# Leaving out the filler matmuls in the waits of norms and behind attentions in a four-layer attention kernel

## The diff under test

`KEEP_WARM` holds how many fillers `keep_warm` runs for each kind of step. The main stream's turn steps (eleven, all but the one behind the load, which returns at once) go from seven fillers to none, its six out_turn steps from two to none. The fillers for queries, up, lin_kv and lin_out stay, and so do all of `MORE_WARM`. In `keep_warm` the two waits on semaphores ahead of the loop stay in place for these steps.

```diff
@@ -51,7 +51,7 @@
 
 MORE_WARM = {"x": 6, "a0q": 3, "a0qs0": 1, "a2l": 4, "y1": 5, "ls": 4, "lct": 2, "lc": 2, "q3": 8, "a4q": 2, "a4qs0": 3,
              "a4m1/0": 4, "a5m0/3": 2, "a5m1/0": 2}
-KEEP_WARM = {"queries": 4, "turn": 7, "up": 2, "lin_kv": 2, "lin_out": 2, "out_turn": 2}
+KEEP_WARM = {"queries": 4, "turn": 0, "up": 2, "lin_kv": 2, "lin_out": 2, "out_turn": 0}
 
```

## The program it belongs to

```python
def reference(x, ctx, ...):
    # L0, L1: post-norm layers, 16 heads of 8
    h  = _layernorm(x + _mha(x, x, ...), ln1_g, ln1_b)
    h2 = _layernorm(h + _mha(h, ctx, ...), ln2_g, ln2_b)
    x  = _layernorm(h2 + relu(h2 @ ff1_w + ff1_b) @ ff2_w + ff2_b, ln3_g, ln3_b)
    ...
    # L2: linear attention, encoder on ctx, decoder on x
    x = x + layernorm(linear_attention(x @ wq, x @ wk, x @ wv) @ wm, g0, b0)
    x = x + layernorm(linear_attention(x @ wq1, src @ wk1, src @ wv1) @ wm1, g1, b1)
    x = x + layernorm(relu(x @ w1) @ w2, g2, b2)
    # L3: pre-norm attentions, then a mixture of 8 experts (top 2)
    q = _ln(x, ...);  x = x + _mha(q, q, ...)
    x = x + _mha(_ln(x, ...), _ln(ctx, ...), ...)
    return x + moe(_ln(x, ...))
```

## Baseline

| what | value |
|---|---|
| time, median of 3 runs | 256.17 us (255.79 to 257.18) |
| the profiled execution's own time | 256.69 us |
| its span, slowest core | 254.6 us (cores 252.8 to 254.6) |
| granted TensorE clock, mean of each core | 0.999 to 1.000 |
| PE busy | 232.9 us (91%), 1985 matmuls |
| DVE busy | 160.8 us (63%) |
| ACT busy | 128.2 us (50%) |
| POOL busy | 49.2 us (19%) |

### Its profile

How to read it: one execution, slowest core, us unless ns; L and a number is a source line. 1 busy time by engine, 2 the same in 40 slices (tenths; PEclk the granted TensorE clock), 3 DMA queues, 4 the chain that set the end, 5 groups by cost and what they waited for, 6 DMA issues and landing times. The chain is left out here.

```text
span 254.6 us, 5363 instructions; the slowest of 8 cores (252.8 to 254.6 us)
## 1 busy us (share of the span) xinstructions
PE 232.9 (91%) x1985; PEld 155.8 (61%) x1985; DVE 160.8 (63%) x587; ACT 128.2 (50%) x273; POOL 49.2 (19%) x130
## 2 busy tenths in 40 slices
PE   6989999799998999888988798999998899899995
PEld 2655565466575887455554565546555465599995
DVE  7589367985737965899677574578825891641111
ACT  7475834477136665155841212236872478364551
POOL 7346122111114110112204121331211020110000
PEclk9999999999999999999999999999999999999999
DMA  5222399302401105010070000002031100000000
GB/s 149 66 45 101 63 290 339 61 1 60 138 0 43 24 3 159 11 29 3 3 199 0 0 3 0 0 8 59 1 114 54 33 0 4 0 3 0 0 3 21
DMA packets 10009, 13.29 MB, mean 52 GB/s; under 512 B 1280, under 2 KB 6968, under 8 KB 9856
## 3 DMA queue, kind: packets, MB, share of 16 engines
q1 hardware_dynamic: 9552, 12.62, 17.5%
q0 software_dynamic: 288, 0.30, 0.5%
q10 hardware_dynamic: 144, 0.04, 0.1%
HBM read 10.40 MB, written 0.13 MB: 41 GB/s over the span
## 5 line engine op out<-in xcount | busy, mean ns | idle before, releaser
L1711 ACT ACTIVATE P<-ST 128x512 f32<-128x512 f32 (+1 forms) x96 | 51.5, 584 | 11.9 <-PE ST L1251 7.4
L2353 DVE TENSOR_REDUCE NEG<-SA 128x2 f32<-128x512 f32 x48 | 29.7, 679 | 1.3 <-PE SA L1199 1.1
L990 PE MATMUL SA<-max_pick,identb 128*128 128x512 bf16 x113 | 28.6, 379 | 0.0
L1848 POOL TENSOR_TENSOR RS<-MV,minus_half 128x2 f32<-128x2 f32 x15 | 10.7, 714 | 76.2 <-DVE MV L2125 76.1
L2349 DVE CUSTOM_DVE_ANT_0 HB<-SA,mask_q 128x256 f32<-128x256 f32 x64 | 22.7, 421 | 2.1 <-PE SA L1199 1.9
L1795 ACT ACTIVATE HB<-ST,COL 128x256 f32<-128x256 f32 x32 | 15.1, 474 | 12.6 <-PE ST L1381 11.7
L1199 PE MATMUL SA<-PK,PQ 128*128 128x256 bf16 (+1 forms) x96 | 16.1, 270 | 4.0 <-DVE NEG L2353 1.0
L1539 PEld LDWEIGHTS W<-EXPERT,HB 128*128 128x128 f32 x120 | 18.0, 191 | 1.4
L1539 PE MATMUL W<-EXPERT,HB 128*128 128x128 f32 x120 | 18.4, 274 | 0.0
L1381 PE MATMUL ST<-XT,EXPERT 128*128 128x256 f32 x62 | 18.4, 383 | 0.0
L1232 PE MATMUL ST<-PQ,PK 128*128 128x256 bf16 x96 | 18.3, 267 | 0.0
(11 more groups left out here) (323 smaller groups left out, 480.0 us busy)
## 6 DMA issues: line engine op xcount, KB each, us to landing
EXPERT<-in_expert_mats SPq DMA_DIRECT2D x8, 512.0 KB, 5.7
ROW<-in_rows SPq DMA_DIRECT2D x1, 1348.0 KB
MAT<-in_mats SPq DMA_DIRECT2D x2, 512.0 KB, 8.9
SQ<-Q SPq DMA_DIRECT2D x27, 32.0 KB
MAT<-in_mats SPq DMA_DIRECT2D x1, 768.0 KB, 12.5
MAT<-in_mats SPq DMA_DIRECT2D x1, 704.0 KB, 4.5
SK<-K SPq DMA_DIRECT2D x18, 32.0 KB
ROW<-in_rows SPq DMA_DIRECT2D x1, 576.0 KB, 6.3
```

The costliest lines, as they stand in the source:

```text
L990: pe.matmul(SA[0][:, :], identb[:, :], max_pick[:, :, :].rearrange("p j c -> p (j c)"), start=True, stop=True)
L1711: act.activation(P[:, *probs(st.g, st.k, 0, used)], ST[n % EXP_BANKS][:, 0:used], ACT.Exp, scale=ATTN_SCALE).then_inc(sem["prob"], 1)
L2353: ins = dve.tensor_reduce(dst, tile, AX.X, ALU.max)
```

## On the chip

The edit cost 3.7% of the run time.

| kernel | median, us | lowest to highest | ratio to the kernel before, 95% interval |
|---|---|---|---|
| before | 256.68 | 255.79 to 260.28 | |
| changed | 267.0 | 265.13 to 267.69 | 1.037 (1.0325 to 1.0414) |

The medians are of all four executions of each kernel; the ratio is of those alone that did not run in a slower state of the chip, and so it is not 267.0 over 256.68.

The account below looks back on a forecast made before the run. The prediction took VectorE and GpSimd, not TensorE, to bound the kernel where the change acts. From 256.2 us, plus 5 for clock falls and minus 0.5 direct gain, it forecast 260.5 us, range 254.8 to 269.0.

Parts of the forecast that it names:

- That the fillers were off the path: At the norms and attention outputs, the 89 removed fillers, 19 us of TensorE time in sum, lie hardly at all on the path.
- A direct gain of 0.5 us: At all seventeen places, eleven norms' turns and six output turns, removing the fillers saves 0.5 us together.
- That the clock might fall in such thin stretches: From 217 to 222 us TensorE would be busy near 2.1 of 5 us without fillers; its clock could fall to 1.2 GHz.
- Two or three falls of 2 us each, 5 us in sum: Behind two or three of the eleven norms the clock falls in a way that matters, 2 us each: plus 5.
- The expert stage as the place to pay: The expert stage, TensorE-bound and busy 25.95 of 26 us, pays 2 us more for 2 us of work at half clock.
- The strongest way to the other side: Waits under 2 us between busy stretches never lower the clock: 255.6 us, or 254.8 if some output turns start earlier.

## Review

### Why the prediction had the direction right and the size wrong

**The main cause.** The change is 3.7% slower because without the seven fillers in each norm's wait TensorE's granted clock falls from 2.4 to 1.2 GHz in some stages, and the real matmuls there take up to twice as long (six products of one projection 2.77 instead of 1.46 us). On the slowest core the clock was low for 31 us ahead of the last instructions; the six stages that held it grew by 7.9 of the 8.4 us that the profiled execution lost, and the four stages behind turn h2 that stayed at the full clock, but for 0.4 us, kept their lengths to 0.04 us without the same fillers. With the norms' fillers put back alone every core's clock was 1.000 and the time 257.45 us, a ratio of 1.0014 (0.9986 to 1.0042). With all 89 fillers in place but 16 columns wide instead of 512 it was 265.97 us, a ratio of 1.0369, as without them.

The Trainium skill, "TensorE: Matmul & The Clock Gate", states in "Part 1: The HAM clock gate" that a monitor of how busy TensorE has been gates its clock, and that it has two levels, 1.2 and 2.4 GHz. The traces here agree: slices inside a low stretch show 0.50, all others 1.00, and kernels that differ in the fillers alone differ in how long the clock was low.

The eleven turns, in order, are called h1, h2, x1, y1, y2, x2, d0, d1, q3, q4 and h3 below; h3 opens the expert stage, and a stage is what lies between the first transposes of two turns.

**That the fillers were off the path: right.** The prediction held that the seven fillers filled a wait which the norm's last VectorE step ended anyway. At the turn h2 the first transpose waited 0.25 us behind 1.67 us of fillers before, and 1.76 us without them, both times for the norm's last VectorE step.

**A direct gain of 0.5 us: wrong, it is nothing.** Stages at the full clock were as long without the fillers as with them (28.51 and 28.53 us, 27.06 and 27.07 us). With only the out_turns' twelve fillers left out the kernel took 257.45 us, no less than before: behind the attention ahead of h2 they had been over before the scaled output for which the second transpose still waited 0.24 us.

**That the clock might fall in such thin stretches: right.** It was weighed from one stretch, the 5 us around the turn h3, near 2.1 of 5 us busy by the sum. In the changed kernel that stretch is busy 2.58 of 5 us, and on core 1 the clock held just there; it fell at y1, y2, d0, d1 and q4.

**Two or three falls of 2 us each, 5 us in sum: the step that failed.** The direction came from it and the size missed: 4.3 us more were forecast for the median and 10.3 us measured. No row stood behind either factor: not behind the number of falls, and not behind the 2 us of work at half clock in each. The number was the larger miss. On core 1 the clock fell five times, at y1, y2, d0, d1 and q4, was low for 3.4 to 10.2 us each time, and six of the eleven stages grew by 7.9 us in sum, 1.6 us to a fall. The cost of one fall was somewhat too high: a low stretch of 3.4 us cost from 0.5 us (y1 to y2 on core 0 of the kernel with fillers back at the five middle turns, 30.61 for 30.11 us) to 1.7 us (h2 to x1 on core 0 of the changed kernel, 8.46 for 6.78 us). That the cost goes by how much of a stage waits on TensorE fits these figures, but was not measured. What was missed is that the middle of the kernel, from y2 to q3, is a row of short stages between norms, 5.15 to 11.91 us each in the kernel before. A low stretch around y2 lasted 10.2 us on core 1 and up to 13.7 us on others, through the next norm. Those four stages alone cost core 1 5.1 us; with their fillers back they returned to their old lengths on all cores.

**The expert stage as the place to pay: wrong for most cores.** The prediction priced the fall there, because that stage is bound by TensorE. In the changed kernel it held the full clock on six of eight cores, with 33.37 us for 33.41 on core 1. On cores 4 and 6 the clock was low for 3.4 us behind h3, and from that turn to the end they took 34.8 us, 1.4 us more.

**The strongest way to the other side: wrong.** It said that waits of under 2 us between busy stretches never lower the clock. The clock did fall around such waits, and not each time: at the same wait of 1.76 us at turn h2 the clock of core 0 fell and that of core 1 did not. Nor is the wait alone what counts: with the two fillers behind each attention put back and the norms' left out, the wait at h2 was 1.76 us as well, and no core fell there. The Trainium skill, the same page and part, says that the monitor's phase is free of the kernel's start, so that the number of cold matmuls varies from run to run; the traces agree as far as they go, since in one execution of one program the clock fell at different turns on different cores, and around the turn h2 it began to be low anywhere from 1.19 us ahead of the turn to 1.32 us behind it.

**What stays open.** The profiled execution lost 8.4 us and the median 10.3 us; the other executions have no trace, and their cores' mean clocks went down to 0.929 instead of 0.941, which fits more low clock but is not shown. With fillers back at the five turns y2, x2, d0, d1 and q3 alone the time was 263.58 us, 1.1 us above the range expected, because the low clock elsewhere rose from 10.9 to 12.4 us on the mean of the cores and sat more often in the two stages, h2 to x1 and behind h3, where a low stretch of 3.4 us costs 1.4 to 1.7 us; why it moved there is open. What decides at which turn a fall comes was not isolated. Nor is the spread of 28.98 to 31.0 us of the stage h1 to h2 at the full clock explained, which shows with and without fillers.

### What to carry to other kernels

Filler matmuls in a wait cost nothing here, as they ended before what TensorE waits for; judge them by the granted clock in the stages behind them, with the kernel cut at instructions that both traces share, rather than by busy shares. Price their removal by rows of short, thin stages first, where the clock doesn't come back between waits, and only then by the long stage that is bound by TensorE. Fillers next to a wait back each other up: two behind each attention were worth nothing beside seven in the norm, and 0.9% of the time without them (a ratio of 1.0279 with those two at full width and the norms' left out, against 1.0369 with all 89 only 16 columns wide, on the same chip).

### What the runs showed of the hardware that was not expected

- The clock fell to half around waits of only 1.53 to 2.07 us: those at y1, y2, d0, d1 and q4 on core 1 were 2.07, 1.76, 1.53, 1.84 and 1.76 us. The wait alone does not decide it: at h2 and q4 it was 1.76 us too with two fillers put back behind each attention, and all eight cores held the full clock there.
- The low stretches of the changed kernel ahead of its last instructions lasted 3.4 us each or longer: 6.8, 10.2 or 13.7 us.
- Falls are not the same on the eight cores of one execution: the changed kernel's stage h2 to x1 took 6.78 us on core 1, 6.79 on core 3, and 7.91 to 9.46 us on the six others.
- An idle TensorE costs nothing by itself: the stage x1 to y1, with 2.07 us of idle time ahead of turn y1 instead of 0.55, was 0.02 us longer.
